# Direct rows loaded by units of 128 KB transfers into four slots, instead of by pieces of 256 KB transfers into two

## The chip, the cores and the metric

The kernel runs on one core of one Trainium2 chip. The metric is device time in microseconds; the time of the kernel before is the median of three runs. Beside those there is one profiled execution, from which all rows come.

## What is computed

The input is 16 channels of a 2048 x 2048 matrix in float32. The reference normalizes it in 8 groups of two channels, puts the result through a layer that mixes channels and knows 15 ways of pairing, summing and transposing the two axes, and adds the input back:

```python
def _L0_conv_ref(X, weights, bias):      # 15 partitions of {in0, in1, out0, out1}
    for i, blocks in enumerate(PARTITIONS):
        Y += _basis_apply(X, weights[i], blocks, eye_n, ones_n)
    return Y + jnp.sum(bias)
def _gn(v, G=8, eps=1e-5): ...           # mean and variance over two channels and the whole plane
x = x + _L0_conv_ref(_gn(x), L0_conv_weights, L0_conv_bias)
```

Two of the 15 terms need every element: the matrix mixed over channels, and its transpose mixed over channels. The others are sums over rows, over columns, of the diagonal or of everything, which come back as vectors along rows, along columns or on the diagonal, and as a constant.

## The kernel before

**First stage.** 256 loads of 1 MB (`load_tile`, L270) bring in the whole input once; VectorE, ScalarE and TensorE form sums and squares. Then a short chain of small operations makes the mixing matrix `mix` and the vectors `along`, `per_row` and `on_diag`.

**Main stage.** The plane is cut into 8 x 8 blocks of 256 x 256. 28 pair blocks handle a block (r, s) above or below the diagonal together with its mirror (s, r); then 8 diagonal blocks follow. For a block, partitions 0 to 63 of the tile `mixed_in` (LOWER) hold the rows of block (r, s) as they lie in memory ("direct"), 16 channels by 4 quarters of the rows; partitions 64 to 127 (UPPER) hold block (s, r) transposed ("turned"). One matrix multiplication with `mix` then gives both outputs. A block has 8 units (UNITS) of 8 rows of each quarter, 2048 columns of `mixed_in`; two units are a piece. `mixed_in` holds four units.

The work of the engines for unit k of block p:

- SyncE's queue (`block_rows`, L306 to L328) issues the direct loads with `load_rows` (L256 to L258). One piece is four transfers, one for each quarter `rr`, of 16 channels x 16 rows x 1 KB. Piece kk + 2 takes the slot of piece kk, and its loads wait until TensorE has multiplied both units of that piece (semaphore `mixed` at 2 kk + 2). The semaphore of a slot rises by 64 (PIECE_DMAS) a piece.
- VectorE transposes strips in 32 x 32 squares from the tile `turned` into `mixed_in` UPPER (`turn`, L634), 4 units ahead (LEAD), and transposes results back from `result` into `turned` (`turn_back`, L733). Both are one 64 x 2048 instruction per unit. In diagonal blocks there is no turning back; two small instructions add the diagonal (L718, L726).
- TensorE (`mix_block`) waits for the direct loads (L535), for `turned_ready` and for an evacuated half of PSUM, and then does four multiplications with `mix` (L542) and four that add the vector along the row (L548). It then raises `mixed`.
- ScalarE evacuates PSUM into `result` with eight instructions per unit (L456). Ahead of each even unit it waits until the stores from that slot of `result` have landed (`direct_stored`). Behind units 5, 6, 7 and 0 it also issues four loads of strips each for `turned` (`load_strips`, L262).
- GpSimd issues all stores: for every piece 16 transfers of 64 KB from `result` (`store_piece`, L340), and in pair blocks ahead of them four transfers of 256 KB from `turned` (`store_channels`, L344), which belong to the block before.

Ahead of the loop SyncE's queue issues 16 strips for block 0, the direct loads of its first four units, and then, once `along_ready` has reached 4, 16 strips for block 1. The loads asked for in `block_rows` come behind these.

Of the kernel before, what the change touches and what calls it, by code (L numbers as in the profile page):

```python
# [33 lines left out]
Q = 4  # L34
H = C * Q
LOWER, UPPER = 0, H
B = 256
NB = N // B
M_BLOCK = B // Q
M_UNIT = 8  # L40
UNIT = M_UNIT * B
UNITS = M_BLOCK // M_UNIT
PIECE = 2 * UNIT
PIECES = UNITS // 2
# [7 lines left out]
STRIPS_NEXT = {5: range(0, 4), 6: range(4, 8), 7: range(8, 12)}  # L52
STRIPS_LATE = range(12, 16)
PIECE_DMAS = Q * 16
PIECE_STORES = C * 16
ALL_DIRECT = BLOCKS * PIECES // 2 * PIECE_STORES
STRIP_DMAS = C * 16
# [49 lines left out]
def program(nc, x, weights, bias, consts, out):  # L107
    with ExitStack() as ctx:
# [3 lines left out]
        def sem(name):  # L112
            return ctx.enter_context(nc.semaphore(name))
# [82 lines left out]
        vectors_ready, tables_summed, setup_done = sem("vectors_ready"), sem("tables_summed"), sem("setup_done")  # L196
        scale_kept, means_ready = sem("scale_kept"), sem("means_ready")
        turned_loaded = [sem(f"turned_loaded{k}") for k in range(2)]
        direct_loaded = [sem(f"direct_loaded{k}") for k in range(2)]
        turned_ready, mixed, evacuated, taken = sem("turned_ready"), sem("mixed"), sem("evacuated"), sem("taken")  # L200
        bias_ready, diag_masked = sem("bias_ready"), sem("diag_masked")
        direct_stored = [sem(f"direct_stored{k}") for k in range(2)]
# [3 lines left out]
        def block_of(p, diag):  # L206

            r = p & (NB - 1)
            return (r, r) if diag else (r, (p + (p >> 3) + 1) & (NB - 1))

        def place(eng, p, diag):

            r, s = block_of(p, diag)
            if isinstance(p, int):
                return r, s
            r = eng.snap(eng.to_reg(r))
            return r, r if diag else eng.snap(eng.to_reg(s))

        def direct_dram(t, at_block, kk, rr):
            r, s = at_block  # L220
            return t[:, bass.ds(r * B + (rr * M_BLOCK + kk * 2 * M_UNIT), 2 * M_UNIT), bass.ds(s * B, B)]

        def piece_side(t, base, kk, rr):
            slot = kk % 2
            return t[base + rr:base + H:Q, slot * PIECE:(slot + 1) * PIECE].rearrange("p (m s) -> p m s", s=B)
# [19 lines left out]
        mixed_flat = mixed_in[:, :, :].rearrange("p k n -> p (k n)")  # L245

        def unit_cols(k):

            return ((k // 2) % 2) * PIECE + (k % 2) * UNIT

        def wait_if(eng, semaphore, value):

            if not isinstance(value, int) or value > 0:
                eng.wait_ge(semaphore, value)

        def load_rows(eng, at_block, kk, rr):  # L256
            eng.dma_start(piece_side(mixed_flat, LOWER, kk, rr),  # L257
                          direct_dram(x, at_block, kk, rr)).then_inc(direct_loaded[kk % 2], 16)  # L258

        def load_strips(eng, at_block, par, cs):  # L260
            for c in cs:
                eng.dma_start(channel_side(UPPER, par, c), channel_dram(x, at_block, c)).then_inc(turned_loaded[par], 16)  # L262
# [4 lines left out]
        @block.sync  # L267
        def _(sp):
            def load_tile(c, g):
                sp.dma_start(tiles[:, g % RING1, :], x[bass.ds(c, 1), g * P:(g + 1) * P, :].rearrange("c r s -> (c r) s")  # L270
                             ).then_inc(tile_loaded[g % RING1], 16)

            def tile_free(c, g):

                before = c * TILES_C + (g - RING1 + 1)
                by_act = g % RING1 in ACT_SLOTS
                if by_act:
                    squares = (c * ROUNDS_C + (g // RING1 - 1)) * N_ACT + (ACT_SLOTS.index(g % RING1) + 1)
                    if not isinstance(c, int):
                        before, squares = sp.snap(sp.to_reg(before)), sp.snap(sp.to_reg(squares))  # L280
                sp.wait_ge(rows_read, before)
                sp.wait_ge(cols_read, before)
                if by_act:
                    sp.wait_ge(squares_read, squares)

            load_tile(0, 0)
            sp.dma_start(all_consts, consts).then_inc(consts_loaded, 16)
            for g in range(1, TILES_C):
                if g >= RING1:
                    tile_free(0, g)  # L290
                load_tile(0, g)
            with sp.Fori(1, C) as c:
                for g in range(TILES_C):
                    tile_free(c, g)
                    load_tile(c, g)

            first = block_of(0, False)
            load_strips(sp, first, 0, range(C))
            sp.wait_ge(sums_kept, ROUNDS)
            for kk in range(2):  # L300
                for rr in range(Q):
                    load_rows(sp, first, kk, rr)
            sp.wait_ge(tables_summed, 1)
            sp.wait_ge(along_ready, 4)
            load_strips(sp, block_of(1, False), 1, range(C))

            def block_rows(p, diag=False, next_diag=False, last=False):
                here = place(sp, p, diag)
                following = None if last else place(sp, p + 1, next_diag)
                piece_mixed = [p * UNITS + (2 * kk + 2) for kk in range(PIECES)]  # L310
                if not isinstance(p, int):
                    piece_mixed = [sp.snap(sp.to_reg(n)) for n in piece_mixed]
                for kk in range(PIECES // 2 if last else PIECES):
                    sp.wait_ge(mixed, piece_mixed[kk])
                    for rr in range(Q):
                        if kk < PIECES // 2:
                            load_rows(sp, here, kk + 2, rr)
                        else:
                            load_rows(sp, following, kk - 2, rr)

            with sp.Fori(0, PAIR_BLOCKS // 2 - 1) as i:
                block_rows(i * 2)
                block_rows(i * 2 + 1)
            block_rows(PAIR_BLOCKS - 2)
            block_rows(PAIR_BLOCKS - 1, next_diag=True)
            with sp.Fori(PAIR_BLOCKS // 2, BLOCKS // 2 - 1) as i:
                block_rows(i * 2, True, True)
                block_rows(i * 2 + 1, True, True)  # L328
            block_rows(BLOCKS - 2, True, True)
            block_rows(BLOCKS - 1, True, last=True)  # L330
# [49 lines left out]
        def _(act):  # L380
# [56 lines left out]
            def evacuate_block(p, par, next_diag=False, then_diag=False, left=3, first=False):  # L437
# [4 lines left out]
                for k in range(UNITS):  # L442
# [6 lines left out]
                    if k % 2 == 0:  # L449

                        wait_if(act, direct_stored[(k // 2) % 2], (p * 2 + k // 4) * PIECE_STORES)
                        wait_if(act, taken, p * UNITS + k)
# [28 lines left out]
        def _(pe):  # L481
# [49 lines left out]

            def mix_block(p, par):
                for k in range(UNITS):
                    if k % 2 == 0:
                        pe.wait_ge(direct_loaded[(k // 2) % 2], p * (2 * PIECE_DMAS) + (k // 4 + 1) * PIECE_DMAS)  # L535
                    pe.wait_ge(turned_ready, p * UNITS + (k + 1))
                    pe.wait_ge(evacuated, p * UNITS + (k + 1))
                    units_m = BANK // B
                    banks = [psum[:, 4 * (k % 2) + j, :] for j in range(4)]
                    for j in range(4):  # L540
                        lo = unit_cols(k) + j * BANK
                        nc.tensor.matmul(banks[j], mix[:, :],  # L542
                                         mixed_flat[:, lo:lo + BANK],
                                         start=True, stop=False, skip_group_check=True)
                    if k == 0:
                        pe.wait_ge(bias_ready, p * 2 + 2)
                    for j in range(4):
                        one = nc.tensor.matmul(banks[j], spread[0:VP, :],  # L548
                                               along_now[:, par, :].unsqueeze(1).to_broadcast([VP, units_m, B]),
                                               start=False, stop=True, skip_group_check=True)  # L550
                    one.then_inc(mixed, 1)

            with pe.Fori(0, BLOCKS // 2) as i:
                mix_block(i * 2, 0)
                mix_block(i * 2 + 1, 1)
# [231 lines left out]
```

## Time and profile before

| what | value |
|---|---|
| median of three runs | 2966.89 us (2959.13 to 2970.05) |
| the profiled execution | 2944.65 us |
| its span in the profile | 2943.0 us |
| mean granted clock of TensorE | 0.797 of full speed |
| first stage, up to the first mixing of block 0 | 0 to 694 us |
| pair blocks | 694 to about 2470 us |
| diagonal blocks | about 2470 to 2943 us |
| bytes moved | 842.34 MB |

The main stage has 288 units. In the pair blocks one unit takes about 7.8 us (424 direct loads, four for each piece of two units, are issued in the 1660 us from 780 to 2440). The profile's chain of work that ended last tells at each step what released the next one. A busy share near one of the DMA engines tells that packets were under way, and not that more could not have been.

### The profile page before, as it was taken

To read this page: it belongs to the slowest core of one execution; us is meant where nothing else is said; L and a number is where in the kernel's file an instruction comes from. 1 tells how busy PE (TensorE), PEld (TensorE's weight loads), DVE (VectorE), ACT (ScalarE), POOL (GpSimd) and SP (SyncE) were. 2 spreads that over 40 slices of the span, in tenths; PEclk is the share of its full clock that TensorE was granted. 3 is DMA by queue.
4 is the path that set the end of the run, shared out by engine and by line. 5 is a ranking of instruction groups with operands and counts; after the bars stand their busy time and mean duration, and the time that the engine had idled before them with its cause. 6 is when DMAs were issued, how large, how long until landed. Compare 5 with 4: busy or idle time off the path is not lost.

```text
span 2943.0 us, 31570 instructions
## 1 busy us (share of the span) xinstructions
PE 1977.9 (67%) x5594; PEld 686.1 (23%) x5594; DVE 2398.3 (81%) x2102; ACT 1287.0 (44%) x2840; POOL 1699.0 (58%) x2756
## 2 busy tenths in 40 slices
PE   5666666665767667666676676666766776777775
PEld 0000000012322222222232222222222222222222
DVE  7777777768898999998998999999999997555553
ACT  5566566652443333434344334333433343444443
POOL 0000000002687777877777787877877788666777
PEclk7666666667888888887887887888887888888888
DMA  9999999997799999999999999999999999999997
GB/s 404 421 421 421 421 422 422 421 354 147 208 277 259 279 269 243 271 266 266 265 279 250 265 270 273 275 277 263 269 266 274 259 296 267 221 221 216 219 205 125
DMA packets 571652, 842.34 MB, mean 286 GB/s; under 512 B 178190, under 2 KB 473102, under 8 KB 538766
## 3 DMA queue, kind: packets, MB, share of 16 engines
q1 hardware_dynamic: 202384, 428.17, 43.8%
q0 software_dynamic: 220160, 270.38, 36.3%
q10 hardware_dynamic: 148990, 142.68, 16.3%
q14 instruction: 100, 0.82, 0.1%
q8 instruction: 18, 0.29, 0.0%
HBM read 570.75 MB, written 268.44 MB: 285 GB/s over the span
## 4 chain that ended last, share of the span: by engine, by line
issue 48%; DMA 21%; ACT 11%; POOL 6%; ACTq 5%; POOLq 3%; PE 3%; DVE 1%; SPq 1%; DVEq 0%
DMA turned<-in_x 12%; DMA out<-result 7%; ACT mixed_in L404 6%; POOL out L340 5%; ACTq L262 4%; ACT result L456 4%; POOLq L340 3%; PE psum L542 2%; DMA mixed_in<-in_x 2%; POOL out L344 1%; SPq L257 1%; ACT mixed_in L399 1%; DVE mixed_in L634 0%; POOLq L344 0%; PE psum L548 0%
## 5 line engine op out<-in xcount | busy, mean ns | idle before, releaser
L340 POOL DMA_DIRECT2D out<-result x2304 | 1435.2, 623 | 1095.8 <-ACT result L456 782.7
L542 PE MATMUL psum<-mixed_in,mix 128*128 128x512 f32 x2304 | 1296.6, 715 | 698.7 <-ACT result L456 461.6
L456 ACT ACTIVATE result<-psum,per_row_now 128x256 f32<-128x256 f32 x2304 | 862.5, 502 | 1208.2 <-DMA out<-result 733.6
L634 DVE STREAM_TRANSPOSE mixed_in<-turned 64x2048 f32<-64x2048 f32 x288 | 1058.0, 3674 | 7.1
L733 DVE STREAM_TRANSPOSE turned<-result 64x2048 f32<-64x2048 f32 x224 | 824.3, 3680 | 117.4 <-ACT result L456 71.3
L542 PEld LDWEIGHTS psum<-mixed_in,mix 128*128 128x128 f32 x2304 | 514.5, 231 | 1361.5 <-issue 1238.2
L489 PE MATMUL psum<-turned,result 128*32 128x512 f32 x2048 | 424.2, 918 | 217.0 <-DMA turned<-in_x 217.0
L589 DVE BATCH_NORM_STATS2 result<-turned 128x6 f32<-128x512 f32 x640 | 394.6, 679 | 0.0
L344 POOL DMA_DIRECT2D out<-turned x448 | 263.7, 589 | 140.8 <-issue 120.2
L548 PE MATMUL psum<-along_now,spread 96*128 96x512 bf16 x1152 | 297.0, 379 | 7.3 <-ACT along_now L432 7.3
L399 ACT ACTIVATE mixed_in<-turned 128x2048 bf16<-128x2048 f32 x96 | 183.3, 1910 | 229.7 <-DMA turned<-in_x 229.7
L585 DVE SCALAR_TENSOR_TENSOR result<-turned,result 128x128 f32<-128x128 f32 x256 | 71.9, 281 | 155.5 <-DMA turned<-in_x 155.2
L404 ACT ACTIVATE mixed_in<-turned,result 128x2048 bf16<-128x2048 f32 x96 | 191.1, 1992 | 1.0
L489 PEld LDWEIGHTS psum<-turned,result 128*32 128x32 f32 x2048 | 48.3, 130 | 592.8 <-DMA turned<-in_x 590.8
L718 DVE TENSOR_TENSOR diag_add<-on_diag,mask 64x32 f32<-64x32 f32 x64 | 11.4, 178 | 210.8 <-ACT result L456 210.8
L548 PEld LDWEIGHTS psum<-along_now,spread 96*128 96x128 bf16 x1152 | 112.1, 97 | 245.6 <-issue 168.5
L431 ACT COPY per_row_now<-per_row 128x64 f32 (+1 forms) x36 | 8.8, 244 | 159.1 <-issue 110.7
L595 DVE BATCH_NORM_AGGREGATE result<-result 128x2 f32<-128x24 f32 x160 | 23.8, 215 | 0.0
L585 DVE DVE_READ_ACCUMULATOR result<-turned,result 128x1 f32 x256 | 21.0, 82 | 0.0
L404 ACT ACTIVATION_READ_ACCUMULATOR mixed_in<-turned,result 128x1 f32 x96 | 17.9, 187 | 0.0
L399 ACT ACTIVATION_READ_ACCUMULATOR mixed_in<-turned 128x1 f32 x96 | 17.9, 186 | 0.0
L726 DVE TENSOR_TENSOR result<-result,diag_add 64x32 f32<-64x32 f32 x64 | 13.5, 211 | 2.2
(94 smaller groups left out, 111.8 us busy)
## 6 DMA issues: line engine op xcount, KB each, us to landing
turned<-in_x SPq DMA_DIRECT2D x256, 1024.0 KB, 14.3
mixed_in<-in_x SPq DMA_DIRECT2D x576, 256.0 KB, 9.7
out<-result POOLq DMA_DIRECT2D x2304, 64.0 KB, 6.7
turned<-in_x ACTq DMA_DIRECT2D x544, 256.0 KB, 10.5
out<-turned POOLq DMA_DIRECT2D x448, 256.0 KB, 7.5
turned<-in_x SPq DMA_DIRECT2D x32, 256.0 KB, 11.5
result<-in_weights ACTq DMA_DIRECT2D x31, 1.0 KB, 5.9
result<-in_consts SPq DMA_DIRECT2D x1, 290.5 KB, 5.3
```

The lines of the kernel that those rows point to most:

```text
L262: eng.dma_start(channel_side(UPPER, par, c), channel_dram(x, at_block, c)).then_inc(turned_loaded[par], 16)
L340: pool.dma_start(rows, slot.rearrange("p (m s) -> p m s", s=B)).then_inc(direct_stored[kk % 2], 16)
L344: pool.dma_start(channel_dram(out, at_block, c), channel_side(LOWER, par, c)).then_inc(turned_stored[par], 16)
L399: nc.scalar.activation(act_junk[:, n, :], tiles[:, k, :], ACT.Identity, accum_out=act_sums[:, 0, n:n + 1]).then_inc(sums_made, 1)
L404: nc.scalar.activation(act_junk[:, N_ACT + n, :], tiles[:, k, :], ACT.Square, bias=act_means[:, n:n + 1], scale=-1.0, accum_out=act_sums[: ...
L456: one = nc.scalar.activation(result[:, lo:lo + B], banks[:, m, :], ACT.Identity, bias=per_row_now[:, par, k * M_UNIT + m:k * M_UNIT + m + 1])
L489: one = nc.tensor.matmul(psum[32 * j:32 * j + 32, 4, :], const["pick"][:, c:c + 32], tiles[:, g % RING1, j * BANK:(j + 1) * BANK], start=F ...
L542: nc.tensor.matmul(banks[j], mix[:, :], mixed_flat[:, lo:lo + BANK], start=True, stop=False, skip_group_check=True)
L548: one = nc.tensor.matmul(banks[j], spread[0:VP, :], along_now[:, par, :].unsqueeze(1).to_broadcast([VP, units_m, B]), start=False, stop=Tr ...
L589: one = v.bn_stats(chunk_stats[:, k, j, :], tiles[:, k, j * BANK:(j + 1) * BANK])
L634: v.transpose(unit_side(mixed_flat, UPPER, k), unit_strips(UPPER, par, k)).then_inc(turned_ready, 1)
L733: return v.transpose(unit_strips(LOWER, par, k), unit_side(result, LOWER, k))
```

## The change

Direct rows are now loaded a unit at a time. `load_rows` makes transfers of 16 channels x 8 rows x 1 KB, 128 KB each, four for a unit; there are four slots with a semaphore each, which rises by 64 a unit. Unit k + 4 is asked for when `mixed` shows that TensorE has multiplied unit k, and TensorE waits ahead of each unit, where it waited ahead of each even one. The tiles, the columns of a unit in `mixed_in` and all other engines' code stay as they are. Direct loads go from 576 to 1152.

```diff
+SLOTS_IN = 4
-        direct_loaded = [sem(f"direct_loaded{k}") for k in range(2)]
+        direct_loaded = [sem(f"direct_loaded{k}") for k in range(SLOTS_IN)]
-        def load_rows(eng, at_block, kk, rr):
-            eng.dma_start(piece_side(mixed_flat, LOWER, kk, rr),
-                          direct_dram(x, at_block, kk, rr)).then_inc(direct_loaded[kk % 2], 16)
+        def unit_rows(t, at_block, k, rr):
+            r, s = at_block
+            return t[:, bass.ds(r * B + (rr * M_BLOCK + k * M_UNIT), M_UNIT), bass.ds(s * B, B)]
+
+        def unit_slot(t, base, k, rr):
+            lo = unit_cols(k)
+            return t[base + rr:base + H:Q, lo:lo + UNIT].rearrange("p (m s) -> p m s", s=B)
+
+        def load_rows(eng, at_block, k, rr):
+            eng.dma_start(unit_slot(mixed_flat, LOWER, k, rr), unit_rows(x, at_block, k, rr)).then_inc(direct_loaded[k % SLOTS_IN], 16)
-            for kk in range(2):
+            for k in range(SLOTS_IN):
                 for rr in range(Q):
-                    load_rows(sp, first, kk, rr)
+                    load_rows(sp, first, k, rr)
-                piece_mixed = [p * UNITS + (2 * kk + 2) for kk in range(PIECES)]
+                unit_mixed = [p * UNITS + (k + 1) for k in range(UNITS)]
-                for kk in range(PIECES // 2 if last else PIECES):
-                    sp.wait_ge(mixed, piece_mixed[kk])
+                for k in range(UNITS - SLOTS_IN if last else UNITS):
+                    sp.wait_ge(mixed, unit_mixed[k])
                     for rr in range(Q):
-                        if kk < PIECES // 2:
-                            load_rows(sp, here, kk + 2, rr)
+                        if k + SLOTS_IN < UNITS:
+                            load_rows(sp, here, k + SLOTS_IN, rr)
                         else:
-                            load_rows(sp, following, kk - 2, rr)
+                            load_rows(sp, following, k + SLOTS_IN - UNITS, rr)
...
                 for k in range(UNITS):
-                    if k % 2 == 0:
-                        pe.wait_ge(direct_loaded[(k // 2) % 2], p * (2 * PIECE_DMAS) + (k // 4 + 1) * PIECE_DMAS)
+                    pe.wait_ge(direct_loaded[k % SLOTS_IN], p * (2 * PIECE_DMAS) + (k // SLOTS_IN + 1) * PIECE_DMAS)
```

## Rows read from the trace of the kernel before

**Rows 1.** The page: busy time, then the chain that ended last, by engine and line.
```profile
PE 1977.9 (67%) x5594; PEld 686.1 (23%) x5594; DVE 2398.3 (81%) x2102; ACT 1287.0 (44%) x2840; POOL 1699.0 (58%) x2756
...
DMA turned<-in_x 12%; DMA out<-result 7%; ACT mixed_in L404 6%; POOL out L340 5%; ACTq L262 4%; ACT result L456 4%; POOLq L340 3%; PE psum L542 2%; DMA mixed_in<-in_x 2%; POOL out L344 1%; SPq L257 1%; ACT mixed_in L399 1%; DVE mixed_in L634 0%; POOLq L344 0%; PE psum L548 0%
```

**Rows 2.** Windows: PE, PEld, DVE, ACT, POOL busy (instructions), clock, DMA share, GB/s.
```profile
1400.00:1600.00 200.00, 136.35 (x305) 55.55 (x304) 185.49 (x52) 76.21 (x206) 156.30 (x255) 0.83 0.98 265
...
2600.00:2700.00 100.00, 72.51 (x166) 29.60 (x165) 53.92 (x42) 40.59 (x110) 69.21 (x112) 0.86 0.89 205
```

**Rows 3.** The chain in a pair block: start, us, what.
```profile
894.25 0.06 POOL out L340
894.92 12.90 DMA out<-result
907.83 2.53 ACT result L456 x7
910.38 0.13 POOLq L340
911.21 0.07 POOL out L340
911.91 0.06 POOL out L340
```

**Rows 4.** The chain, whole span: its four long pieces on direct loads.
```profile
719.58 14.50 DMA mixed_in<-in_x
...
748.66 13.60 DMA mixed_in<-in_x
778.75 14.69 DMA mixed_in<-in_x
...
2530.09 11.12 DMA mixed_in<-in_x
```

**Rows 5.** The chain from 698 to 734 us: SyncE's queue, then TensorE.
```profile
711.04 2.30 SPq L257
...
713.60 2.38 SPq L257
...
716.23 3.10 SPq L257
...
734.30 6.22 PE psum L542 x8
```

**Rows 6.** VectorE's timeline after the start: start, us, operation, [idle before].
```profile
744.48 3.76 DVE L733 STREAM_TRANSPOSE turned<-result 64x2048 f32<-64x2048 f32 x1 [16.13 <-ACT result L456]
...
805.01 3.71 DVE L733 STREAM_TRANSPOSE turned<-result 64x2048 f32<-64x2048 f32 x1 [1.09 <-ACT result L456]
```

**Rows 7.** Waits from 780 to 2440 us: total, times, longest.
```profile
ACT result L456 <- DMA out<-result: 566.4, 64, 15.9
...
PE psum L542 <- DMA mixed_in<-in_x: 145.9, 20, 14.0
...
DVE turned L733 <- ACT result L456: 54.7, 26, 5.0
...
DVE turned L733 <- DMA out<-turned: 40.5, 18, 8.2
```

**Rows 8.** SyncE's queue, waits from 780 to 2440 us.
```profile
SPq L257 <- PE psum L548: 902.6, 106, 18.6
```

**Rows 9.** Issues of SyncE's queue: duration ns min/median/max; direct loads, 1 MB loads.
```profile
L257 SPq DMA_DIRECT2D mixed_in<-in_x x424: 553/1525/3816, 778.8 to 2438.4; - x142
...
L270 SPq DMA_DIRECT2D turned<-in_x x256: 327/333/782, 0.9 to 632.5; - x128
```

**Rows 10.** DMA from 780 to 2440 us: packets, MB, share; issues, KB, us to landing.
```profile
DMA packets 397746, 443.98 MB, mean 267 GB/s; under 512 B 128430, under 2 KB 343572, under 8 KB 397676
...
q1 hardware_dynamic: 115223, 111.07, 25.9%
...
mixed_in<-in_x SPq DMA_DIRECT2D x424, 256.0 KB, 9.9
out<-result POOLq DMA_DIRECT2D x1696, 64.0 KB, 7.0
```

**Rows 11.** DMA from 2490 to 2943 us: the stores of the diagonal blocks.
```profile
out<-result POOLq DMA_DIRECT2D x496, 64.0 KB, 5.3
```

**Rows 12.** The direct loads of 780 to 2440 us, issue to landing.
```profile
DMA to landing us min/median/max: 6.2/9.9/22.3
```

**Rows 13.** TensorE's wait for a direct load in the diagonal blocks.
```profile
2541.44 5.37 PE L542 MATMUL psum<-mixed_in,mix 128*128 128x512 f32 x8 [3.54 <-DMA mixed_in<-in_x]
```

**Rows 14.** The same wait of TensorE, in total over the whole span.
```profile
PE psum L542 <- DMA mixed_in<-in_x: 203.3, 26, 24.3
```

More of the change, by code:

```diff
@@ L309, in block_rows @@
                 following = None if last else place(sp, p + 1, next_diag)
-                piece_mixed = [p * UNITS + (2 * kk + 2) for kk in range(PIECES)]
+                unit_mixed = [p * UNITS + (k + 1) for k in range(UNITS)]
                 if not isinstance(p, int):
-                    piece_mixed = [sp.snap(sp.to_reg(n)) for n in piece_mixed]
-                for kk in range(PIECES // 2 if last else PIECES):
-                    sp.wait_ge(mixed, piece_mixed[kk])
+                    unit_mixed = [sp.snap(sp.to_reg(n)) for n in unit_mixed]
+                for k in range(UNITS - SLOTS_IN if last else UNITS):
+                    sp.wait_ge(mixed, unit_mixed[k])
                     for rr in range(Q):
-                        if kk < PIECES // 2:
-                            load_rows(sp, here, kk + 2, rr)
+                        if k + SLOTS_IN < UNITS:
+                            load_rows(sp, here, k + SLOTS_IN, rr)
                         else:
-                            load_rows(sp, following, kk - 2, rr)
+                            load_rows(sp, following, k + SLOTS_IN - UNITS, rr)
             with sp.Fori(0, PAIR_BLOCKS // 2 - 1) as i:
```

## The prediction

> **What bounds the kernel now.** I read the page first, then windows by stage, the chain of waits, the waits between 780 and 2440 us, and last the timelines around places where the chain names a direct load.
>
> The busy times [rows 1] name VectorE, but they average over two stages. The direct loads play no part before 650 us, so the windows decide [rows 2]. In a pair stage stretch VectorE is busy 185.49 of 200 us, 93%, GpSimd 156.30, and the DMA engines are shown busy 0.98 of the time at 265 GB/s. In the diagonal stage no engine passes 73% and the DMA share is 0.89 at 205 GB/s. So the pair stage has about 7% of slack against VectorE, and the DMA share has to be weighed as a rival bound (C below).
>
> The chain of waits tells what fills this slack [rows 3]. GpSimd issues stores back to back, one every 0.70 us (911.21 to 911.91), until it runs into a stall: the last store of a slot lands (12.90 us in this row), ScalarE evacuates (2.53 us), GpSimd goes on at 910.38. Over the whole span the chain spends 7% on the landing of stores from `result` [rows 1], 0.07 x 2943 = 206 us, and 2% on direct loads. Those 2% are four pieces, 14.50 + 13.60 + 14.69 + 11.12 = 53.9 us [rows 4]: three at the start of the main stage and one at 2530 us. Between 800 and 2490 us the chain has no long piece on a direct load, although TensorE waits 20 times, 145.9 us, for one there [rows 7]: beside these waits stand ScalarE's 566.4 us of waiting for stores, and TensorE is done ahead of the moment when ScalarE may write.
>
> **The change, part by part.**
>
> *Asked for earlier, waited for by halves.* The odd unit of a piece is asked for at the same count as before, the even one at one unit less; TensorE needs only half a piece to begin. At a unit of 7.8 us (1660 us over 424 loads, of which four make two units [rows 10]) the even unit gains 7.8 us of lead, and in the stretches where TensorE runs unhindered less. What this is worth is read place by place.
>
> First, 719.58 us [rows 4]. SyncE's queue is late here, since its 16 strips of block 1 come ahead; all counts that the loop waits for are reached by then, so nothing is asked for earlier. What is left is the half. The issues are 2.56 and 2.63 us apart (711.04, 713.60, 716.23) [rows 5] for 256 KB each, about 100 GB/s for this queue. Unit 4 then has 0.5 MB less ahead of its last byte: 524 KB / 100 GB/s = 5.2 us. TensorE starts at about 729 instead of 734.30 [rows 5], the next unit's bytes are there by the 734 of before, and its own work on unit 4 takes until 736. If both share more (the whole DMA at 265 GB/s), it is 2.0 us. I take 5. VectorE idles 16.13 us before 744.48 [rows 6], so it can use all of it.
>
> Second and third, 748.66 and 778.75 us. From 744.48 to 805.01 VectorE's timeline has one idle stretch, of 1.09 us [rows 6]: it is the bound there, whatever the chain's last releaser is. Earlier loads are worth 0 to 1 us; I take 0.
>
> Fourth, 2530.09 us: TensorE waits 3.54 us there [rows 13]. The even unit is asked for earlier by more than that. I take 3; at worst 0.
>
> In the pair stage I take 0. VectorE's idle time there is 54.7 us on ScalarE and 40.5 us on stores from `turned` [rows 7], and both come from GpSimd's stores, not from TensorE. The bounds: no gain, or all of the 54.7 us.
>
> *576 transfers more.* Bytes and 1 KB runs are the same. What doubles is what each transfer adds to each engine: one packet that reports its end. The count of q1 shows it: 115223 packets for 424 x 256 = 108544 runs of 1 KB and 424 x 16 = 6784 reports, which make 115328 [rows 10]. So 6784 packets come on top of 397746, 1.7%. They load the DMA engines, but the chain goes by the landing of stores: 1.7% of 206 us is 3.5 us. The upper bound is that every packet is paid by the span at the mean of its queue: 25.9% of 1660 us over 115223/16 = 7201 packets is 60 ns [rows 10]; 576 x 60 ns = 34 us. The lower bound is 0. I take 3.5, because the DMA is not what GpSimd's 0.70 us steps wait for.
>
> *SyncE's queue.* It issues twice as often. One issue takes at least 0.553 us, 1.525 us in the median; one of 128 runs of 8 KB, for 1 MB, 0.333 us [rows 9]. If each of the 424 further issues of the stretch took a whole 0.553 us and the 0.2 us of register work between two issues (711.04 + 2.30 to 713.60 is 0.26 us), it would be 345 us, and the queue waits 902.6 us for TensorE [rows 8]. Covered; nothing but direct loads is queued behind them in the loop, also behind the 144 waits for `mixed` that are new on this queue. Without that cover, the cost would be 0.8 us for each issue.
>
> *Waits of TensorE.* Its 144 new waits, ahead of odd units, are for data asked for at the same time as before. What stands behind them is the unit's multiplications, and for those ScalarE waits; TensorE idles in any case about a third of the time [rows 2]. Nothing is taken.
>
> The sum: 2944.65 - 5 - 3 + 3.5 = 2940.2 us for the profiled execution, 0.15% less. That execution lies 22.2 us below the median of the three runs, of which 1.65 us are outside its span. On the median the forecast is 2966.9 - 4.5 = 2962 us. A difference under 0.5% (15 us) can hardly be told from none with this kernel.
>
> The four transfers of a piece overlap: each takes 6.2 us at least and 9.9 us in the median to land [rows 12], and four fit into 15.7 us. On small transfers there is a rule that speaks against the change. The Trainium skill, "DMA: Bandwidth & Descriptors", Anatomy of one DMA, gives a transfer about 2.0 us plus its bytes over 436 GB/s; as a serial cost that would be an estimate of 4 x 2.3 = 9.2 us for a unit's four loads, more than a unit's 7.8 us, where before it was 4 x 2.6 = 10.4 us for a piece of 15.7 us.
>
> **Rivals.**
>
> A. *The loads do gate the pair stage* (faster). TensorE's 20 waits, 145.9 us, delay ScalarE, and only the inference of the chain hides it; loads in smaller bursts also let stores land sooner. For it: 54.7 us of VectorE's idle time end on ScalarE [rows 7]. Against it: the chain, which has no such piece for 1690 us. It gives up to 54.7 us; I price half, 27 us, with the 4.5 above: 2935 us.
>
> B. *Stores land later* (slower). Four slots keep SyncE's queue filled three units ahead instead of one piece ahead, so a store's packets share the engines with loads for longer, just where the chain stands. Stores take 7.0 us in the pair stage and 5.3 us in the diagonal stage with its lighter traffic [rows 10, 11]. If the median grew by half of this gap, 0.85 us or 12%, the chain's 206 us would grow by 25 us: 2987 us. It decides from about 9% (7.6 us), where 19 us pass the 4.5 gained and 15. Against it: the bytes in a block are the same.
>
> C. *The DMA engines are the bound* (slower). Then every added packet counts: 2967 + 34 - 8 = 2993 us. For it the 0.98, against it that 205 to 265 GB/s stand beside shares of 0.89 to 0.98, so share and throughput don't go together.
>
> D. *Transfers of one queue run one after the other* (much slower). Then four loads of at least 6.2 us [rows 12] cost 24.8 us a unit, 288 x (24.8 - 7.8) = 4900 us more. The trace speaks against it: before, a piece's four would already have taken 24.8 us, more than its 15.7 us. By the serial reading of the Trainium skill's rule (above) this would be 288 x (9.2 - 7.8), an estimate of 400 us more; the overlap in the trace speaks against that reading too.
>
> **How the numbers follow.** Forecast (small terms only) 0.53, A 0.25, B 0.13, C 0.07, D 0.02. Predicted: 2962 us; its own range is 2950 to 2978. The range for 8 in 10 goes down to 2928 (A, with somewhat more than half) and up to 2992 (B, and C nearly). Faster by over 0.5% (under 2952): most of A and a little of the forecast, 0.28. Slower by over 0.5% (over 2982): B, C and D, less B's weaker half, 0.19. Same: 0.53.
>
> **What the profile would show.** TensorE's wait before unit 4 of block 0 ends about 5 us earlier after the last strip; VectorE's 16.13 us shrink as much. Total waits of TensorE for direct loads fall from 203 us [rows 14] to well under 100, and yet the pair stage keeps its 62 us a block and VectorE its 93%. Issues of direct loads are 1152, q1 has some 9,200 packets more, stores from `result` stay near 7.0 us to landing. I am wrong if that landing moves by more than half a us either way, if VectorE's share in the pair stage rises to 96% (A), or falls under 92% (B, C).

## The result and the profile after

The changed kernel takes 2928.59 us (median of four runs, 2921.84 to 2934.01), the kernel before 2963.01 us in the four runs beside them. The ratio is 0.988, 95% interval 0.9849 to 0.9912: about 34 us faster, where 4.5 us had been forecast. Timed again beside other kernels (e1 below) it is 0.9906, 0.9870 to 0.9943.

The two profiled executions are 2944.65 and 2934.01 us, a low one for the kernel before and the highest of the four after. So these two show only 10.6 us of the difference. Where that blurs a reading, the profile of e1, the same changed kernel at 2918.13 us, stands beside them.

Windows of the changed kernel, to be held against [rows 2]; columns as there.

```profile
1400.00:1600.00 200.00, 132.11 (x294) 53.91 (x293) 183.47 (x51) 76.83 (x208) 162.30 (x264) 0.82 0.99 266
...
2600.00:2700.00 100.00, 75.77 (x180) 30.95 (x179) 59.37 (x46) 44.08 (x120) 72.09 (x116) 0.86 0.91 220
```

One window of 200 us says little here, since blocks don't begin at its edges. The whole stretch from 800 to 2400 us does more: the sum of the kernel before, then that of e1.

```profile
sum 1600.00, PE 1090.43 PEld 446.63 DVE 1493.45 ACT 622.09 POOL 1251.47; mean PE 545.21 PEld 223.32 DVE 746.72 ACT 311.05 POOL 625.74
```

```profile
sum 1600.00, PE 1105.14 PEld 449.96 DVE 1513.86 ACT 629.14 POOL 1269.15; mean PE 552.57 PEld 224.98 DVE 756.93 ACT 314.57 POOL 634.58
```

VectorE is busy 1493.45 of 1600 us before and 1513.86 in e1, 93.3% and 94.6%. That is 20 us of work more in the same time. In the profile after it is 94.0%. The transposes back end with the pair blocks; their row of the kernel before, then of e1 (duration ns, first and last start):

```profile
L733 DVE STREAM_TRANSPOSE turned<-result x224: 3608/3684/3760, 698.9 to 2462.5; 64x2048 f32<-64x2048 f32 x112
```

```profile
L740 DVE STREAM_TRANSPOSE turned<-result x224: 3611/3683/3753, 699.5 to 2436.3; 64x2048 f32<-64x2048 f32 x112
```

The last begins at 2462.5 us before, at 2450.0 in the profile after and at 2436.3 in e1; the rest takes 480.5, 482.3 and 480.1 us. So the start and the pair blocks hold the gain, and the diagonal blocks none. Of the 26 us between the kernel before and e1, about 6 come at the start and about 20 in the pair blocks.

VectorE's timeline at the start, against the 16.13 us of [rows 6]:

```profile
741.33 3.77 DVE L740 STREAM_TRANSPOSE turned<-result 64x2048 f32<-64x2048 f32 x1 [12.32 <-ACT result L464]
```

In e1 this wait is 10.27 us.

The waits from 780 to 2440 us, against [rows 7]:

```profile
ACT result L464 <- DMA out<-result: 563.8, 65, 14.8
...
DVE turned L740 <- DMA out<-turned: 46.5, 18, 5.0
DVE turned L740 <- ACT result L464: 38.9, 30, 3.6
...
PE psum L549 <- DMA mixed_in<-in_x: 23.7, 8, 8.2
```

Two of these waits in e1:

```profile
PE psum L549 <- DMA mixed_in<-in_x: 44.4, 16, 8.0
...
DVE turned L740 <- ACT result L464: 26.6, 18, 3.4
```

TensorE's waits for direct loads fell from 145.9 to 23.7 us there, 44.4 in e1 (79.4 over the whole span, [rows 14] had 203.3), and yet ScalarE waits for stores nearly as long as before (545.7 us in e1). What VectorE gained is the wait behind ScalarE: it fell from 54.7 us to 38.9 in the profile after and to 26.6 in e1. Together with the wait for stores from `turned` (40.5, then 47.7 us) that is 21 us less in e1, which is the 20 us of further work above.

SyncE's queue and its issues in the same stretch, against [rows 8] and [rows 9]:

```profile
SPq L266 <- PE psum L555: 169.1, 54, 13.5
```

```profile
L266 SPq DMA_DIRECT2D mixed_in<-in_x x842: 562/1597/4329, 779.1 to 2437.6; - x169
```

This is the row that I had not expected. An issue of 128 KB takes 1.597 us in the median, as one of 256 KB took 1.525 us. The queue's waiting for TensorE fell from 902.6 to 169.1 us: it is now busy for nine tenths of the time.

The DMA in this stretch, against [rows 10]:

```profile
DMA packets 404607, 444.34 MB, mean 268 GB/s; under 512 B 135415, under 2 KB 350284, under 8 KB 404537
...
out<-result POOLq DMA_DIRECT2D x1700, 64.0 KB, 6.4
...
mixed_in<-in_x SPq DMA_DIRECT2D x842, 128.0 KB, 8.4
```

The packets are as forecast: 580870 in the whole span, 9218 more. Stores from `result` land in 6.4 us instead of 7.0. The chain of waits from 800 to 2300 us says where this comes in: its shares by line, of the kernel before, then of e1.

```profile
by line: issue 69.0%; DMA out<-result 8.6%; ACTq L262 5.3%; POOL out L340 5.3%; ACT result L456 4.6%; POOLq L340 3.7%; POOL out L344 1.3%; POOLq L344 0.9%; PE psum L542 0.6%; POOLq L216 0.3%; POOLq L217 0.2%; POOLq L361 0.1%; PE psum L548 0
```

```profile
by line: issue 72.5%; POOL out L348 5.5%; DMA out<-result 4.5%; POOLq L348 3.8%; ACT result L464 3.6%; ACTq L270 3.2%; POOL out L352 1.4%; PE psum L549 1.2%; DVE mixed_in L641 1.0%; POOLq L352 0.9%; DMA out<-turned 0.9%; DVE turned L740 0.7
```

The landing of stores falls from 8.6% to 4.5% of 1500 us, 129 to 68 us (5.7% in the profile after). In its place "issue" rises from 69.0% to 72.5%. Most of it is the time between two stores that GpSimd issues back to back [rows 3].

### The profile page after: what moved, and what is told of

Read it like the earlier page. It is cut to its first block, busy times and chain, and to the rows that moved or that the text cites. A ratio compares the mean times of both kernels' runs of the same rounds, so it can differ in the third digit from the quotient of the medians.

```text
span 2932.3 us, 33202 instructions
## 1 busy us (share of the span) xinstructions
PE 1979.8 (68%) x5594; PEld 684.2 (23%) x5594; DVE 2399.0 (82%) x2102; ACT 1288.0 (44%) x2840; POOL 1699.1 (58%) x2756
## 2 busy tenths in 40 slices
DMA packets 580870, 842.40 MB, mean 287 GB/s; under 512 B 187406, under 2 KB 482318, under 8 KB 547982
## 4 chain that ended last, share of the span: by engine, by line
issue 48%; DMA 19%; ACT 11%; DVE 5%; ACTq 4%; POOL 4%; POOLq 3%; SPq 3%; PE 3%; DVEq 0%
DMA turned<-in_x 12%; ACT mixed_in L412 6%; DMA out<-result 5%; ACT result L464 4%; ACTq L270 4%; POOL out L348 3%; DVE mixed_in L641 2%; SPq L266 2%; POOLq L348 2%; PE psum L549 2%; DVE turned L740 1%; DMA mixed_in<-in_x 1%; DMA out<-turned 1%; POOL out L352 1%; ACT mixed_in L407 1%
## 5 line engine op out<-in xcount | busy, mean ns | idle before, releaser
L725 DVE TENSOR_TENSOR diag_add<-on_diag,mask 64x32 f32<-64x32 f32 x64 | 11.3, 177 | 197.1 <-ACT result L464 196.9
```

## The experiments

Two theories stood against each other at first. L: the gain comes from the lead of the loads, from when they are asked for and waited for. S: it comes from their size, because smaller transfers let stores land sooner. Ratios are to the kernel before, timed beside them.

**e1, the changed kernel again.** No edit.

> The changed kernel itself, timed again beside the others of this group on one chip. Both theories expect about 0.988 of the kernel before. Theory L (lead): the gain comes from when loads are asked for and waited for. Theory S (size): it comes from transfers of 128 KB instead of 256 KB, whatever their timing, because the stores between them land sooner (median 6.4 instead of 7.0 us in the pair stage).

Measured: 0.9906 (0.9870 to 0.9943). It stands beside e2 to e4, on the same chip.

**e2, small transfers with the timing of before.**

```diff
-                unit_mixed = [p * UNITS + (k + 1) for k in range(UNITS)]
+                unit_mixed = [p * UNITS + (k // 2 * 2 + 2) for k in range(UNITS)]
-                    pe.wait_ge(direct_loaded[k % SLOTS_IN], p * (2 * PIECE_DMAS) + (k // SLOTS_IN + 1) * PIECE_DMAS)
+                    if k % 2 == 0:
+                        for h in range(2):
+                            pe.wait_ge(direct_loaded[(k + h) % SLOTS_IN], p * (2 * PIECE_DMAS) + (k // SLOTS_IN + 1) * PIECE_DMAS)
```

> 128 KB transfers, but asked for and waited for by pieces as before. Theory L expects no gain, or a loss of up to 10 us for 576 more transfers: ratio 1.000 to 1.003. Theory S expects the whole gain: 0.988, with the stores at about 6.4 us.

Measured: 1.0396 (1.0354 to 1.0438). Neither theory had this. With the timing of before, the transfers of 128 KB cost 4%. Stores do land sooner, 5.9 us in the median from 780 to 2440 us, but this does not help. The chain of waits from 800 to 2300 us tells why:

```profile
by line: SPq L266 31.8%; PE psum L551 23.1%; DMA mixed_in<-in_x 21.5%; issue 10.9%; PE psum L557 4.4%; ACTq L270 1.9%; ACT result L464 1.8%; DVE mixed_in L643 1.6%; DVE turned L742 1.3%; DMA out<-result 1.3%; POOL out L348 0.4%; POOLq L348 
```

SyncE's issuing, which stood at 1% in the chain of before [rows 1], is 31.8%, and the landing of direct loads 21.5%. Eight issues of about 1.8 us (1.535 us in the median, and register work) come to 14 us, and a landing of 8 us behind them makes 22 us, against two units of lead, 15.7 us. Read group by group from 800 to 2300 us, the traces show the same: from the first issue of a request to the landing of its last transfer it takes 21.1 us in the median in e2 and 17.5 us in the kernel before, both with 15.7 us of lead, and 14.6 us in e1, with a lead of three units, 23.5 us.

**e3 and e4, half of the new timing each.** e3 has e2's second hunk alone (asked for by units, waited for by pieces); e4 has its first alone (asked for by pieces, waited for by units).

> 128 KB transfers asked for by units, but TensorE waits for both units of a piece ahead of the even one. Theory L: if it is the spreading of requests, most of the gain stays (0.990); if it is the wait by halves, it goes (0.998). Theory S: 0.988 in any case.

Measured: 0.9961 (0.9935 to 0.9988).

> 128 KB transfers asked for by pieces, TensorE waits unit by unit. Theory L: the other half of the split: 0.990 if the wait by halves counts, 0.999 if only the requests do. Theory S: 0.988 in any case.

Measured: 0.9934 (0.9904 to 0.9964). So each half of the timing by itself takes back more than the 4% that the small transfers cost, and both together (0.9906) are no worse, though the interval overlaps with those of e3 and e4. TensorE's waits for direct loads from 780 to 2440 us are 524.0 us in e2, 432.6 in e3, 218.7 in e4 and 44.4 in e1, while the stores land in 6.4, 6.4 and 6.5 us in e3, e4 and e1. S alone is refuted by e2. L alone as I had put it, with e2 at 1.000 to 1.003, is refuted too.

**e5, transfers of 64 KB.** Eight for a unit, each 4 rows instead of 8:

```diff
-                for rr in range(Q):
+                for rr in range(2 * Q):
-            return t[:, bass.ds(r * B + (rr * M_BLOCK + k * M_UNIT), M_UNIT), bass.ds(s * B, B)]
+            return t[:, bass.ds(r * B + (rr % Q * M_BLOCK + k * M_UNIT + rr // Q * M_UNIT // 2), M_UNIT // 2), bass.ds(s * B, B)]
```

> The changed kernel with eight transfers of 64 KB for a unit instead of four of 128 KB, 2304 in all. Theory P: under load an issue on SyncE's queue costs a fixed time of about 1.6 us plus 0.25 us of register work, whatever its size (the median is 1.53 us at 256 KB and 1.56 us at 128 KB). Then a unit takes at least 8 x 1.8 = 14.4 us, and the kernel about 650 + 288 x 14.5 = 4800 us. Theory B: the issue time goes by bytes that have to drain ahead of it; then it falls to about 0.8 us and the kernel stays within 1% of the changed one.

Measured: 1.3508, 3976 us. Theory P is right in kind and too high in size, and a stretch of the chain shows why. From 1559.72 to 1571.70 us GpSimd issued stores, with two pauses of 0.38 and 0.21 us, and then nothing until 1589.83:

```profile
1570.10 1.74 SPq L266
...
1572.09 1.89 SPq L266
...
1574.23 1.82 SPq L266
...
1576.30 0.56 SPq L266
...
1577.10 0.56 SPq L266
...
1589.60 0.56 SPq L266
```

The issue of one and the same transfer takes 1.7 to 1.9 us while stores are under way and 0.56 us some 5 us after GpSimd has stopped. Starved as it is, this kernel has fewer stores in a given time, so its median falls to 0.606 us, and SyncE's issuing is still 87.4% of its chain from 780 to 2400 us. The median hides here that there are two groups; the mean from 800 to 2300 us is 1.16 us. With 0.25 us of register work eight such issues take 11.3 us, and (3976 - 694) / 288 is 11.4 us a unit.

**e6, the strips' bytes nearly gone.**

```diff
+                    eng.dma_start(channel_side(UPPER, par, c)[:, 0:1, :], channel_dram(x, at_block, c)[:, 0:1, :]).then_inc(turned_loaded[par], 16)
```

> The changed kernel with ScalarE's strip loads cut to an eighth of their bytes from block 2 on (the rest of the turned input is left as it was, so this part of the output is not computed from fresh data). Counts of all issues stay. If SyncE's issues are slow because of the other loads' traffic, their median falls from 1.56 us to well under 1; if it is a cost of issuing as such, or comes from the stores, it stays at about 1.5 us. The time: at most down to VectorE's busy time, about 2860 us.

Measured: 2957.86 us, one run; the median of SyncE's issues is 1.816 us, so the strips' traffic is not what slows them. With ScalarE's loads out of the way SyncE's issuing becomes 89.0% of the chain from 780 to 2400 us. It gains nothing (the kernel before took 2950.43 us beside it) while it moves 208 instead of 268 GB/s.

**e7, the stores' bytes nearly gone.**

```diff
-                    pool.dma_start(rows, slot.rearrange("p (m s) -> p m s", s=B)).then_inc
+                    pool.dma_start(rows[:, 0:1, :], slot.rearrange("p (m s) -> p m s", s=B)[:, 0:1, :]).then_inc
```

> The changed kernel with the stores from result cut to one of their 16 rows (15 of 16 rows of the direct output are not written). Counts of all issues stay. If GpSimd's stores are what slows SyncE's issues, their median falls to under 1 us; else it stays. If the landing of the stores is what is left of the stalls of the pair stage, ScalarE's waits for it vanish and the kernel comes to about 2850 us.

Measured: 2769.08 us, one run. SyncE's issues from 780 to 2400 us:

```profile
L266 SPq DMA_DIRECT2D mixed_in<-in_x x870: 553/562/2120, 780.2 to 2388.7; - x174
...
DMA to landing us min/median/max: 3.8/7.1/15.4
```

The median is 0.562 us at the same number of stores, now of 4 KB. So the number of stores alone does not slow the issue of loads. VectorE's two transposes are 61% of this kernel's chain. ScalarE's waits for stores fell to 114.5 us, and the time came out 81 us below the 2850 us that were expected.

**e8, the strips on SyncE's queue, in the kernel before.** ScalarE's calls of `load_strips` are taken out, and behind the loads of the last two pieces of each block stands:

```diff
+                    if then_any and kk >= PIECES // 2:
+                        if kk == PIECES // 2:
+                            sp.wait_ge(turned_ready, ...)
+                        load_strips(sp, then, par, range((kk - 2) * 8, (kk - 1) * 8))
```

> The kernel before (256 KB transfers by pieces), but the strips are issued on SyncE's queue, 8 behind each of the last two pieces of a block, instead of by ScalarE between its evacuations. It tells what ScalarE's stalls in issuing cost: 118 us of the chain of before stand on those issues. If they matter, 0.985 or lower; if SyncE's queue, with twice the issues of 1.5 us, makes the direct loads late as much, 1.01 or higher, which would show that issues on this queue are no longer covered.

Measured: 1.0652 (1.0598 to 1.0707). That is about as many further issues on this queue as in the change, and here no finer timing makes up for them: strips and direct loads are 32.5% and 23.1% of the chain as issues, and 19.9% is the landing of direct loads.

**e9 and e10, one unit later.** e9 has `(k + 2)` for `(k + 1)` in the changed kernel, e10 `(2 * kk + 3)` for `(2 * kk + 2)` in the kernel before.

> The changed kernel, each unit's loads asked for one unit later (unit k + 4 when unit k + 1 has been multiplied): two units of lead instead of three. If the lead of the direct loads sets the pair stage, this loses most of what the change gained or more: a unit's four issues (7 us) and a landing (8 us) make 15 us against a lead of two units, 15.6 us, so 1.00 of the kernel before or slower. If the lead doesn't matter (the prediction's own step: no gain in the pair stage), it stays at 0.99.

Measured: 1.0046 (1.0018 to 1.0073); stores land in 6.4 us as in the changed kernel.

> The kernel before, each piece's loads asked for one unit later (at 2 kk + 3 instead of 2 kk + 2): four issues (7 us) and a landing (10 us) make 17 us against a lead of one unit, 7.8 us. If TensorE's waits for direct loads are hidden behind the stores with much to spare, the ratio stays within 1.01; if they are near the path already, nearly all of the 7.8 us of each piece come through: 144 x 7.8 = 1120 us less what other slack takes, 1.2 or more.

Measured: 1.3231 (1.3204 to 1.3258), 3897 us. Nearly all of a unit's time comes through: 3897 - 2947 = 950 of the 1120 us. With e9 the lead is shown to matter in both kernels: one unit less costs 1.4% in the changed kernel (1.0046 against 0.9906, on different chips) and 32% in the kernel before. That one was on the edge: 7 us of issuing and 10 us of landing against 15.7 us of lead, with ScalarE's waits for stores to cover the rest. The slower clock is not what e10 pays for: from 800 to 2400 us the granted clock is 0.73 there and 0.83 to 0.84 before, but a multiplication with `mix` (L542) takes 742 ns in the mean instead of 721.

**e11 and e12, the stores issued by quarters.** 4 stores of 256 KB for a piece instead of 16 of 64 KB; e11 on the changed kernel, e12 on the kernel before:

```diff
-                for c in range(C):
-                    rows = out[c, ...].rearrange("(q m) s -> q m s", q=Q)[...]
-                    slot = result[UPPER + c * Q:UPPER + (c + 1) * Q, ...]
-                    pool.dma_start(rows, slot.rearrange("p (m s) -> p m s", s=B)).then_inc(direct_stored[kk % 2], 16)
+                for rr in range(Q):
+                    pool.dma_start(direct_dram(out, at_block, kk, rr), piece_side(result, UPPER, kk, rr)).then_inc(direct_stored[kk % 2], 16)
```

> The changed kernel with the stores from result issued by quarters of the rows as the loads are: 4 of 256 KB for a piece instead of 16 of 64 KB. GpSimd's issuing falls from 14 to about 5 us a piece. If stores delay SyncE's issues by their count, the median issue falls from 1.56 us to near 0.56 and SyncE's queue has slack again; if by their bytes, it stays. If GpSimd's issuing is what bounds the pair stage beside VectorE, the kernel comes near VectorE's 59 us a block: about 2840 us, 0.965.

> The same edit of the stores on the kernel before. If the change's gain is one of lead for the direct loads, it remains between this and the run on the changed kernel (this about 0.98, the other 0.965); if it came through GpSimd's stores alone, both are equal.

Measured: e11 0.9558 (0.9538 to 0.9579), 2815 us, the fastest complete kernel of this study; e12 1.0317 (1.0241 to 1.0394). The same edit gains on one kernel and loses on the other, where 0.98 had been expected. With it, loading by units is worth 7.4% (0.9558 / 1.0317 = 0.926). SyncE's issues, e11 and then e12:

```profile
L266 SPq DMA_DIRECT2D mixed_in<-in_x x862: 553/676/4713, 780.1 to 2389.5; - x173
...
DMA to landing us min/median/max: 4.1/9.5/30.3
```

```profile
L257 SPq DMA_DIRECT2D mixed_in<-in_x x388: 562/562/4724, 787.8 to 2378.9; - x194
...
DMA to landing us min/median/max: 5.7/13.4/34.9
```

At the same bytes of stores the median issue is 0.676 and 0.562 us: with e7 this says that neither the number nor the bytes of the stores alone gives 1.6 us. It is no clean split, though. The median hides two groups again: from 800 to 2300 us the mean is 1.04 us in e11, against 1.42 in e1 and 0.69 in e7. And the edit changes more than number and size: a store of 64 KB reads 4 partitions of `result` and writes one channel, one of 256 KB reads 16 partitions and writes 16 channels. No run changes the number of stores without this. In e12 a piece's four loads go out at once beside the rest of the traffic and land in 13.4 us instead of 9.9, so that from the first issue to the last landing it takes 22.0 us where the kernel before took 17.5; the landing of direct loads is 44.5% of its chain, where in e11 it is 0.9%.

## Why the prediction was wrong

**The pair stage at 0 us.** This step failed: the forecast put the lead of the direct loads in the pair stage at nothing, because the chain had no long piece on one there, and about 20 us came (e1 against the kernel before). Rival A, with 0.25, had the right sign and, at 2935 us, nearly the time. Its row was the right one too: of the 54.7 us that VectorE waited for ScalarE it priced half, 27 us, and 28 us went in e1 and 16 us in the profile after. The sign that was named for it, VectorE at 96%, would have needed more than that half: 27 us less in a stage of 1776 us makes 93.3% to 94.8%, and 94.6% came. e9 and e10 show what the chain couldn't: it tells what the last releaser was, not how close the next one stood. TensorE's 20 waits, 145.9 us [rows 7], were the sign of a lead that is used up in part of the pieces. Part of the 20 us may have come through earlier landing of stores (below).

**SyncE's queue as covered.** I priced each further issue at the minimum of [rows 9], 0.553 us, although the median of 1.525 us stood beside it. 345 us were forecast and 902.6 - 169.1 = 733 us came. It stayed covered only with finer timing: without it e2 costs 4%, and e8, with about as many further issues, 6.5%, while either half of the timing was enough (e3, e4). This mistake runs against the gain that I missed. Timing by units took back more than 4% and I had priced it at 0 there.

**Stores near 7.0 us to landing.** The prediction called itself wrong if this moved by over half a us, and it moved by 0.6. In all four kernels with 128 KB transfers (e1 to e4) it is 5.9 to 6.5 us, also with the timing of before. The chain's own term for it fell from 129 to 68 us in e1. My reading is that SyncE's queue, slow for each transfer, now hands out half the bytes at a time, so that a store meets fewer loads. How much of the 34 us comes that way and how much through fewer late starts of TensorE is not separated: the only run that has the earlier landing without the finer timing is e2, and there its loss stands on top.

**Right.** The start: VectorE's idle stretch went from 16.13 to 12.32 us and to 10.27 in e1, 3.8 and 5.9 where 5 was forecast, and TensorE's two later waits for loads there went away without further gain. The further packets came as counted, 9218. Rival C fell, since e11 moves 280 GB/s in the pair stage where the changed kernel moves 268, and so did D, as a unit's four loads of 8.4 us overlap within 7.8 us. Rival B's four filled slots did not make stores land later.

**Smaller terms.** The diagonal stage's 3 us did not come (480.5 us before, 482.3 and 480.1 after): the chain of the changed kernel no longer names a load at 2530 us, but one at 2889.72 us, of 7.88 us, and that of e1 two, at 2564.76 and 2620.00 us. The 3.5 us that more packets were to add to the landing of stores came out the other way, as above. And the 1.65 us between a run's time and its span are no part of the 22.2 us by which the profiled run lies below the median.

**The rule for small transfers.** The Trainium skill, "DMA: Bandwidth & Descriptors", Anatomy of one DMA, gives a DMA on GpSimd's path about 2.0 us beside its bytes; the prediction used this for loads on SyncE's queue and set it aside as overlapping. The landing does overlap here, four loads of 8.4 us within 7.8 us. What does not overlap is the issue on one queue, 1.6 us for each while small stores run, shown by e2, e5 and e8. The same page, Issuing engines are not separate DMA queues, calls the time to initiate a DMA usually small relative to the DMA itself; at 128 KB this kernel's trace doesn't agree, with 1.6 us of issue to 8.4 us of landing and four in a row.

## What to carry to other kernels

Price a further DMA issue at what its queue shows under the kernel's own traffic, not at the minimum (and at the mean, where the durations fall in two groups as here), and compare a queue's idle time with that. A wait that is on no chain can still stand right behind it: compare the lead of a load (work between request and use) with issue plus landing for the whole group, and where they are within a few us, a later or finer request will show. Split loads and the timing together: here the split alone lost 4%, the timing returned it, and both were worth 1%; once GpSimd's stores were issued in fewer, larger transfers, 7%.

## What the runs showed of the hardware

- The issue of a load on SyncE's queue depends on GpSimd's stores. For 64 KB it took 0.56 us some 5 us after GpSimd had stopped and 1.7 to 1.9 us while its stores of 64 KB were under way (e5). For 128 and 256 KB the medians were 1.597 and 1.525 us, with 0.56 us as the least. With stores of 4 KB the median was 0.562 us (e7), and with four stores of 256 KB instead of sixteen of 64 KB 0.676 us (e11; mean 1.04 us).
- GpSimd's time for a store goes by the store and not by its bytes: in the mean 0.521 us at 4 KB (e7), 0.623 us at 64 KB (the kernel before) and 0.564 us at 256 KB (e11), so that with fewer stores its busy time from 800 to 1600 us fell from 627 us (e1) to 243 us.
- The mean busy share of the DMA engines was 0.93 to 1.02 in stretches of 800 us that moved from 250 to 280 GB/s (e12, e11), and 1.01 in the first 300 us of the kernel before, with its loads of 1 MB, at 417 GB/s. So it doesn't tell whether they are the bound.
